# Rotary projections as three float32r products of split operands instead of one fp32 product

**Trace summary.** The page is one execution under the profiler, slowest core; times in us unless marked ns, Lnnn a source line. Parts: engine busy times, 40 slices in busy tenths (PEclk is TensorE's granted clock), DMA queues, the critical chain, the costliest instruction groups (busy, mean ns, idle before and its releaser), DMA issues. The chain is left out here.

```text
span 3309.7 us, 67762 instructions
## 1 busy us (share of the span) xinstructions
PE 2574.7 (78%) x25176; PEld 1641.3 (50%) x25176; DVE 2196.2 (66%) x4926; ACT 1641.3 (50%) x3219; POOL 735.4 (22%) x722
## 2 busy tenths in 40 slices
PE   7788869778887986777767777699982477737998
PEld 3333328433433753444444444588852355526887
DVE  7488886667775675998989999533345355555333
ACT  3498855324445433997989999422222011113222
POOL 2233442200000323554545555000003000000000
PEclk9899979869998987998999999899996555557999
DMA  3433311253431126022221020300003822213000
GB/s 123 122 64 63 63 66 57 100 70 52 51 39 63 51 100 111 1 27 28 27 27 22 9 24 1 158 1 1 1 14 48 59 27 31 27 38 153 1 1 26
DMA packets 290397, 161.24 MB, mean 49 GB/s; under 512 B 206368, under 2 KB 258608, under 8 KB 288048
## 3 DMA queue, kind: packets, MB, share of 16 engines
q1 hardware_dynamic: 281648, 156.68, 23.3%
q10 hardware_dynamic: 8448, 0.54, 0.3%
HBM read 105.46 MB, written 43.12 MB: 45 GB/s over the span
## 5 line engine op out<-in xcount | busy, mean ns | idle before, releaser
L1279 ACT ACTIVATE ad_e<-ps,ad_nm 128x1024 f32<-128x1024 f32 (+7 forms) x512 | 384.5, 759 | 93.4 <-DVE ad_nm L1340 91.4
L1340 DVE TENSOR_REDUCE ad_nm<-ps 128x1 f32<-128x1024 f32 (+7 forms) x512 | 369.3, 748 | 49.5 <-PE ps L1210 48.8
L365 PE MATMUL ps<-warm,ident_b 128*128 128x512 bf16 x704 | 251.1, 453 | 101.7 <-ACT ad_prT L1264 100.1
L1313 POOL TENSOR_TENSOR ad_e<-ad_e,ad_c 128x128 f32<-128x128 f32 (+7 forms) x256 | 293.3, 1146 | 16.1 <-DVE ad_rz L1353 9.9
L1208 PE MATMUL ps<-ad_k_st,ad_q_st 96*128 96x512 bf16 (+3 forms) x768 | 213.3, 339 | 89.6 <-ACT ad_e L1279 47.6
L615 ACT ACTIVATE ab_e<-ps 128x512 f32<-128x512 f32 (+3 forms) x384 | 167.5, 490 | 205.0 <-PE ps L532 159.1
L1105 DVE TENSOR_TENSOR g_it<-g_ge,ps 128x512 f32<-128x512 f32 x128 | 88.0, 688 | 261.5 <-PE ps L1059 255.6
L1364 DVE CUSTOM_DVE_ANT_0 ad_t<-ad_e,ad_rz 128x128 f32<-128x128 f32 (+7 forms) x256 | 223.7, 874 | 3.7 <-ACT ad_pr L1287 2.5
L1057 PE MATMUL ps<-g_x_high,g_w 128*128 128x512 f32 x512 | 202.8, 396 | 9.6 <-PEq L49 9.6
L1058 PE MATMUL ps<-g_x_low,g_w 128*128 128x512 f32 x512 | 202.2, 395 | 0.0
L1306 POOL TENSOR_TENSOR ad_e<-ad_e,later_k 128x128 f32<-128x128 f32 x256 | 118.7, 464 | 375.3 <-ACT ad_e L1279 375.3
(11 more groups left out here) (359 smaller groups left out, 6409.6 us busy)
## 6 DMA issues: line engine op xcount, KB each, us to landing
g_w<-split SPq DMA_DIRECT2D x16, 1536.0 KB, 16.5
aa_q_st<-scr_a SPq DMA_DIRECT2D x48, 256.0 KB, 6.1
split<-f_split SPq DMA_DIRECT2D x16, 768.0 KB, 3.9
ad_q_st<-scr_d SPq DMA_DIRECT2D x48, 256.0 KB, 9.7
scr_a<-pa_parts SPq DMA_DIRECT2D x24, 384.0 KB, 2.5
scr_d<-pd_parts SPq DMA_DIRECT2D x20, 384.0 KB, 2.5
aa_k_st<-scr_a SPq DMA_DIRECT2D x48, 128.0 KB, 6.4
ab_q_row<-scr_b SPq DMA_DIRECT2D x48, 128.0 KB, 4.2
```

Source lines behind the costliest of these rows:

```text
L365: pe.matmul(m.ps[:, bank, :], m.ident_b[:], m.warm[:], start=True, stop=True)
L1279: act.activation(e[:, u % EB, s, 0:L], src, ACT.Exp, bias=nm[:, u % EB, s:s + 1], accum_out=z[:, u % EB, s:s + 1]).then_inc(exped[s], 1)
L1313: pool.tensor_tensor(e[:, k, 1, 0:L], e[:, k, 1, 0:L], c[:, k:k + 1].to_broadcast([P, L]), ALU.mult).then_inc(mixed, 1)
L1340: dve.tensor_reduce(nm[:, u % EB, s:s + 1], src, AX.X, ALU.max, negate=True).then_inc(maxed[s], 1)
```

**Starting point.**

| what | value |
|---|---|
| median of 3 runs | 3324.21 us (3317.3 to 3329.31) |
| profiled execution's own time | 3311.39 us |
| its span | 3309.7 us |
| mean granted TensorE clock | 0.868 |
| busy: TensorE / VectorE / ScalarE / GpSimd | 78% / 66% / 50% / 22% of the span |
| stage pa: load of the weights issued at | 10.04 us |
| stage pa: products from, last one of q and k starts at | 23.7 us, 105.7 us |
| stage pa: the last copy of v starts at | 122.80 us |
| stage pb: products of q and k | 607.6 to 648.5 us |
| stage pd: products of q and k | 1198.3 to 1266.7 us |

**Reference program.**

```python
def _L0_attn_a_ref(X, Wq, Wk, Wv, Wo):
    q = (X @ Wq).reshape(b, t, NH, HD).transpose(0, 2, 1, 3)
    k = (X @ Wk).reshape(b, t, NKV, HD).transpose(0, 2, 1, 3)
    v = (X @ Wv).reshape(b, t, NKV, HD).transpose(0, 2, 1, 3)
    cos, sin = _rope_cos_sin(t, HD, X.dtype)
    q = q * cos + _rotate_half(q) * sin
    k = k * cos + _rotate_half(k) * sin
    ...
x = x + _L0_attn_a_ref(_layernorm(x, axis=-1), ...)   # 16 q heads, 8 kv heads of 32: stage pa
...
x = x + _L0_attn_b_ref(_layernorm(x, axis=-1), ...)   # 16 q heads, 4 kv heads of 16: stage pb
...
x = x + _L1_attn_a_ref(_layernorm(x, axis=-1), ...)   # 16 x 2 q heads, 4 kv heads: stage pd
```

**Patch.** Normalised x and the weights are each split into a part rounded to float32r (`high`) and the rest (`low`), and each fp32 matmul becomes three float32r matmuls: high x high, high x low and low x high. x is split in `norm_transpose` by its existing branch for `high` and `low`: ScalarE copies each of the 8 blocks from PSUM, and VectorE subtracts. Before, VectorE and ScalarE copied 4 blocks each. The weights are split by GpSimd within the same phase, a copy and a subtraction for each piece of up to 1024 elements a partition. TensorE's wait for all four loads becomes waits for the split pieces.

```diff
--- before.py
+++ after.py
@@ -200,19 +200,35 @@
 
     ph = Phase(nc, tag)
     PB = 4
-    w = ph.sb("w", [P, KC, 2 * tiles * P])
+    w = ph.sb("w", [P, KC, 2, tiles * P])
     wv = ph.sb("wv", [P, KC, kv * hd])
+    w_high, w_low = ph.sb("w_high", [P, KC, 2, tiles * P], F32R), ph.sb("w_low", [P, KC, 2, tiles * P], F32R)
+    wv_high, wv_low = ph.sb("wv_high", [P, KC, kv * hd], F32R), ph.sb("wv_low", [P, KC, kv * hd], F32R)
+    x_high, x_low = ph.sb("x_high", [P, KC, TOK], F32R), ph.sb("x_low", [P, KC, TOK], F32R)
+    w_loaded, w_rounded, w_split = ph.sem("w_loaded"), ph.sem("w_rounded"), ph.sem("w_split")
+    pieces = [(mt, min(mt + 2, tiles)) for mt in range(0, tiles, 2)]
     cos = ph.sb("cos", [P, T])
     sin = ph.sb("sin", [P, T])
     loaded = ph.sem("loaded")
 
     def loads(sp):
-        sp.dma_start(w[:], w_d.rearrange("(k p) n -> p k n", p=P)).then_inc(loaded, 16)
-        sp.dma_start(wv[:], wv_d.rearrange("(k p) n -> p k n", p=P)).then_inc(loaded, 16)
+        sp.dma_start(w[:].rearrange("p k s n -> p k (s n)"), w_d.rearrange("(k p) n -> p k n", p=P)).then_inc(w_loaded, 16)
+        sp.dma_start(wv[:], wv_d.rearrange("(k p) n -> p k n", p=P)).then_inc(w_loaded, 16)
         sp.dma_start(cos[:], cos_d).then_inc(loaded, 16)
         sp.dma_start(sin[:], sin_d).then_inc(loaded, 16)
 
-    norm_transpose(nc, m, tag + "n", loads=loads)
+    def split_weights(pool):
+        pool.wait_ge(w_loaded, 32)
+        for n, (lo, hi) in enumerate(pieces):
+            cols = slice(lo * P, hi * P)
+            pool.tensor_copy(w_high[:, :, :, cols], w[:, :, :, cols]).then_inc(w_rounded, 1)
+            pool.wait_ge(w_rounded, n + 1)
+            pool.tensor_tensor(w_low[:, :, :, cols], w[:, :, :, cols], w_high[:, :, :, cols], ALU.subtract).then_inc(w_split, 1)
+        pool.tensor_copy(wv_high[:], wv[:]).then_inc(w_rounded, 1)
+        pool.wait_ge(w_rounded, len(pieces) + 1)
+        pool.tensor_tensor(wv_low[:], wv[:], wv_high[:], ALU.subtract).then_inc(w_split, 1)
+
+    norm_transpose(nc, m, tag + "n", loads=loads, high=x_high, low=x_low, pool_work=split_weights)
     tc = ph.sb("tc", [P, 2, QB])
     ts = ph.sb("ts", [P, 2, QB])
     r = ph.sb("r", [P, 2, QB])
@@ -235,22 +251,28 @@
 
         @block.tensor
         def _(pe):
-            pe.wait_ge(loaded, 64)
             for n, (mt, tb) in enumerate(items):
+                if tb == 0 and mt % 2 == 0:
+                    pe.wait_ge(w_split, mt // 2 + 1)
                 if n >= 2:
                     pe.wait_ge(turned, 2 * (n - 1))
+                cols, tok = slice(mt * P, (mt + 1) * P), slice(tb * QB, (tb + 1) * QB)
                 for s in range(2):
+                    out = m.ps[:, 2 * (n % 2) + s, :]
                     for k in range(KC):
-                        col = (s * tiles + mt) * P
-                        last = pe.matmul(m.ps[:, 2 * (n % 2) + s, :], w[:, k, col:col + P],
-                                         m.xnT[:, k, tb * QB:(tb + 1) * QB], start=(k == 0), stop=(k == KC - 1))
+                        pe.matmul(out, w_high[:, k, s, cols], x_high[:, k, tok], start=(k == 0), stop=False)
+                        pe.matmul(out, w_high[:, k, s, cols], x_low[:, k, tok], start=False, stop=False)
+                        last = pe.matmul(out, w_low[:, k, s, cols], x_high[:, k, tok], start=False, stop=(k == KC - 1))
                 last.then_inc(product, 1)
+            pe.wait_ge(w_split, len(pieces) + 1)
             for t in range(TILES):
                 if t >= 4:
                     pe.wait_ge(v_copied, t - 3)
+                out, tok = m.ps[:, 4 + t % 4, 0:kv * hd], slice(t * P, (t + 1) * P)
                 for k in range(KC):
-                    last = pe.matmul(m.ps[:, 4 + t % 4, 0:kv * hd], m.xnT[:, k, t * P:(t + 1) * P], wv[:, k, :],
-                                     start=(k == 0), stop=(k == KC - 1))
+                    pe.matmul(out, x_high[:, k, tok], wv_high[:, k, :], start=(k == 0), stop=False)
+                    pe.matmul(out, x_high[:, k, tok], wv_low[:, k, :], start=False, stop=False)
+                    last = pe.matmul(out, x_low[:, k, tok], wv_high[:, k, :], start=False, stop=(k == KC - 1))
                 last.then_inc(v_product, 1)
 
         @block.vector
@@ -279,7 +301,7 @@
 
             if vpad > hd:
                 dve.memset(v_sb[:], 1.0).then_inc(padded, 1)
-            dve.wait_ge(loaded, 64)
+            dve.wait_ge(loaded, 32)
             for n in range(len(items)):
                 rotate(n)
                 if n >= 1:
```

**Predicted.** It took TensorE's fp32 products and the VectorE-GpSimd alternation to bound the item loop together, at about 3.43 us per item. Terms: 16.7 + 1 - 2.5 - 7 = +8 us, so 3332 us, range 3318 to 3346.

**Effect.** The kernel now needs 0.62% more time.

The changed kernel takes 3340.72 us (median of 6 runs, 3335.87 to 3345.8), the kernel before 3319.38 us (median of 6, 3312.23 to 3329.31). The ratio is 1.0062, 95% interval [1.0042, 1.0082]: slower by 21 us. The profiled execution's span is 3338.1 us, that of before 3309.7.

What follows compares the result with a forecast made beforehand.

Steps and rivals of the forecast that it cites:

- The loop gains nothing: Item loop: VectorE and GpSimd exclude each other, 3.43 us per item whatever TensorE does; the loop stays near 3.4.
- The rival that the loop would fall to about 2.75 us: Item loop: lock with GpSimd dissolves, 56 items give back 38 us, time 3294 us; chance of faster 0.12.
- The price of three float32r products: Item loop, TensorE: three take about 0.65 us instead of 0.85, so 2.6 us per item.
- The first product done 0.8 us sooner per stage: Start of the item loop: only the first product comes sooner, 0.8 us in each of three stages, -2.5 us.
- Splitting x costs 2.7 us a stage: Ahead of the loop: ScalarE copies eight blocks instead of four, VectorE's last subtraction behind, +2.7 us per stage.
- GpSimd's split of the weights: Ahead of the products: 12.5 us of GpSimd work in pa; start +9 in pa, about +5 in pd, pb +2.7 alone.
- 16.7 + 1: Ahead of the products: +16.7 us over the three stages, perhaps +1 for VectorE held off by GpSimd in the norm.
- The v tiles: Behind the item loop: v tiles, 12 at TensorE's pace of 0.87 us, gain 2 to 2.7 us per stage, -7.
- the forecast gain of about 2 us: V tiles behind the item loop: a gain of 2 to 2.7 us per stage from cheaper products.

**Why the prediction was right in its direction, and where it missed.**

The forecast was 3332 us, slower by 8, within 3318 to 3346; the time is 3340.72, slower by 21. The main cause of the outcome is the work put ahead of the products while the item loop could not use cheaper ones: the phase between the first statistics and the first product grew by 21.6 us over the three stages, and the loops gave back 3.6. A second cause is the v tiles, +10.9 us.

- **The loop gains nothing: right.** The claim was that VectorE and GpSimd, taking turns on SBUF, hold an item at 3.43 us whatever TensorE does. It came to 3.37 us from the fourth item of each stage on (a mean of 3.24 to 3.31 over a stage) with products that need 2.7. Moving GpSimd's one operation to VectorE, which then does more work, brought the period to 3.00 us; the same move without the change left it at 3.43. Two limits had coincided, and the change lowered one. One reading was too broad: that VectorE had no idle time was true only from the eleventh item of each stage on, 26 of the 56 items, and ahead of them TensorE alone set the 3.43. The rival that the loop would fall to about 2.75 us came true for two intervals a stage, 2.66 and 2.72 us, before the two engines were in step again.
- **The price of three float32r products: right in size.** Estimated at 0.65 us instead of 0.85 on 512 columns, measured 3 x 0.228 = 0.68. The estimate's own terms, 3 x (0.39 - 0.16), give 0.69 and not 0.65, so TensorE needs 2.7 us per item and not 2.6; nothing hung on it. The Trainium skill, FP8 and Floating Point Precision, section "TensorE Precision Notes", counts four passes for true fp32. The trace is close to that: an fp32 product takes 0.854 us, 3.7 times the 0.228 of a float32r one.
- **The first product done 0.8 us sooner per stage: wrong.** With x split, TensorE idles longer ahead of the products and begins at half clock: the first products, nine of them in stage pa, start 0.427 us apart instead of 0.228. VectorE's first multiplication came 4.8, 5.0 and 5.5 us behind the first product, before 3.8 in each: +4.0 us instead of -2.5. With x split and the fp32 products kept, they came 5.5, 5.5 and 6.8 us behind, so the delay belongs to the split of x. The shorter period, of the first three intervals above all, made up for it, -7.6 from the first to the last item, and the loops ended at -3.6.
- **Splitting x costs 2.7 us a stage: right.** Split alone it added 3.4, 2.3 and 2.6 us ahead of the products. The late first item above is a further price of it, which the forecast did not have.
- **GpSimd's split of the weights: right effect, wrong path, under-sized.** The forecast let stage pa wait for GpSimd's end near 31 us and took pb to be free of it, with 1 us in all for VectorE being held off. In fact GpSimd ended at 29.4 us in pa, 3.7 us ahead of the first product, and the cost was VectorE standing still beside it: two scalings showed 3.61 us instead of 0.73. That pa grew by 9.4 us, with 9 forecast, is luck: the amount came by another path. By that same path pd grew by 7.0 us instead of 5 and pb by 5.2 instead of 2.7. With the work on the weights left out the three norm phases were 13.3 us shorter in all, and the kernel 8 to 13 us faster. Together with the split of x that is 21.6 us, where 16.7 + 1 had been forecast.
- **The v tiles: the step that failed.** They were to gain 7 us and cost 10.9. The forecast carried the ratio 3 to 4 of 512 columns over to tiles of 256 and 64. On 64 columns a float32r matmul starts every 0.111 us at full clock and one on 256 columns every 0.120, so the time no longer falls with the columns: six of them, 0.67 us, stand against four fp32 records of 0.107, 0.43 us. Those tiles also run at half clock, 0.213 us each, before the change and after it, so a tile went from 0.85 to 1.28 us, and 12 x 0.43 = 5.1 us were lost in each of pb and pd. With v alone back in fp32 both spans returned to 10.8 us and the kernel was 7 to 9 us faster. The Trainium skill, TensorE: Matmul & The Clock Gate, section "LDWEIGHTS (loading the stationary operand)", prices a weight load by its columns alone; for 128 columns its formula gives 107 ns, an estimate. The 0.111 us at full clock is close to it, and the 0.213 at half clock is twice as much.
- **The half clock in v.** In pa, where the columns are 256, the forecast gain of about 2 us was there and the clock took it: TensorE idled 5.3 us ahead of the tiles instead of 2.4 and then worked at half clock for 5.8 us. With filler matmuls in that time the clock stayed up and the v copies spanned 9.3 us, against 11.9 in the changed kernel and 11.1 before. In pb and pd the clock held for 1.9 us of v tiles behind the filler, and then it fell to 0.50 with TensorE busy on 64-column matmuls without a gap.

Two of the errors pushed the same way, +17.9 us in v and +3.9 ahead of the products; the late first item was absorbed in the loop. The time reached 3340.72 us of an allowed 3346: the range held because it was wide enough for these errors, which is in part luck, and not because each term was right. What stays open: the rest of the kernel, which the change does not touch, took between 3025 and 3038 us in the traces, for no reason that these runs show.

**What to carry to other kernels.**

Before making one engine's work cheaper, work out the period of the others in steady state: if a chain of VectorE and GpSimd instructions on SBUF adds up to about the same period, hardly anything is gained (here 3.37 us instead of 3.43), and removing the alternation can be worth more than removing work. Background work on GpSimd is not free while VectorE works on SBUF; price it by VectorE's stretched instructions, not by when GpSimd is done. Three cheap products replace one fp32 product only where the moving side is wide: on 64 columns count the matmuls, not the columns, and keep those tiles as they were.

**What the runs showed of the hardware that was not expected.**

- With filler matmuls up to 0.61 us ahead of pb's v tiles the granted clock was 1.00, and it fell to 0.50 after 18 matmuls of 64 columns back to back, with TensorE busy, and stayed there for the 12 us until the end of the stage. In pa, on 256 columns, it did not fall; without the filler it came back 5.8 us after the tiles began, while pb without it stayed at 0.50 for 15 us.
- A VectorE instruction of 128x4 elements showed 1.76 us instead of 0.16 beside GpSimd's 2.35 us subtraction, which had begun 0.6 us before it and ended 0.02 us before it. The holding goes both ways: in the item loop GpSimd's remainder, recorded 0.13 us behind the start of VectorE's, showed 1.57 us, and 1.15 where VectorE's was out of the way.
- VectorE with five unstretched operations per item (3.00 us) is faster than VectorE with four and GpSimd with one (3.37 us).
